# Issuing the x0 row writes and the id loads from ScalarE's queue

### What does this kernel compute?

```python
e = jnp.stack([tbl_0[ids[:, 0]], ..., tbl_38[ids[:, 38]]], axis=1)   # (B, 39, 16)
x0 = xk = e
for idx, (W, b) in enumerate(params):                      # three layers, 128 outputs each
    z = jnp.einsum('bhd,bkd,hks->bsd', x0, xk, W) + b[None, :, None]
    z = jax.nn.relu(z)
    if idx != n_layers - 1:
        half = z.shape[1] // 2
        xk = z[:, :half, :]
        direct.append(z[:, half:, :])
    else:
        direct.append(z)
z = jnp.sum(jnp.concatenate(direct, axis=1), axis=-1)
h = jnp.concatenate([z, dense_ctx], axis=1)
h = jnp.maximum(h @ W_top1 + b_top1, 0.0)
h = jnp.maximum(h @ W_top2 + b_top2, 0.0)
y = h @ W_top3
```

### What was edited?

The two pairs of writes of x0T move from SyncE's program to ScalarE's, each right behind the copy that fills its half, with a wait for that copy. The load of the next ids moves to ScalarE as well, behind the copy to embD. SyncE keeps the other transfers in the same order, with the same waits.

```diff
@@ sync
-            for g in range(HALVES):
-                sp.wait_ge(s_trout, g + 1)
-                write_x0(0, g)
             sp.wait_ge(s_x0w[0], 32)
             load_rot(0, 0)
...
-            sp.wait_ge(s_gather, 16 * FIELDS)
-            load_ids(1)
...
-                    if k == 2 and not last(b):
-                        sp.wait_ge(s_gather, gathered(b + 1))
-                        load_ids(b + 2)
-                        sp.wait_ge(s_trout, 3 * b + 4)
-                        write_x0(b + 1, 0)
...
                             load_bcB(nb, nk, q)
-                            if q == 0 and k == 2 and not last(b):
-                                sp.wait_ge(s_trout, 3 * b + 5)
-                                write_x0(b + 1, 1)
@@ scalar, fields_side_by_side
                 nc.scalar.activation(embD[:, :, :].rearrange("p d f -> p f d"), emb[:, :, :], ACT.Copy
                                      ).then_inc(s_embD, 1)
+                act.dma_start(ids_sb[:, :], ins["ids"][bass.ds(b * P + P, P), :]).then_inc(s_ids, 16)
+
+            def write_x0(b, g):
+
+                for odd in range(2):
+                    act.dma_start(x0_rows(0, b * BCOLS + (2 * g + odd) * CHUNK,
+                                          [[PITCH, FIELDS], [FIELDS * PITCH, COPIES], [1, CHUNK]]),
+                                 x0T[odd * FIELDS:(odd + 1) * FIELDS, g, :].unsqueeze(1).broadcast_to(
+                                     [FIELDS, COPIES, CHUNK])).then_inc(s_x0w[g], 16)
@@ scalar, transposed
                 nc.scalar.activation(x0T[:, g, :], misc[:2 * FIELDS, :], ACT.Copy).then_inc(s_trout, 1)
+                act.wait_ge(s_trout, n)
+                write_x0(b, g)
```

More of the change, by code:

```diff
@@ L281, in weights_of, with x0_rows @@
                 yield kind, raw[:rows, 2 * pos:2 * pos + tiles, :], slice(w, w + tiles), rows
+        def x0_rows(row, col, dims):
+            return bass.AP(tensor=x0_dram.tensor, offset=col + row * PITCH, ap=dims)
         def run(engine, body):
@@ L308, in load_dense @@
                 sp.dma_start(dense[:, :], ins["dense_ctx"][bass.ds(b * P, P), :]).then_inc(s_dense, 16)
-            def x0_rows(row, col, dims):
-                return bass.AP(tensor=x0_dram.tensor, offset=col + row * PITCH, ap=dims)
             def load_rot(b, k):
@@ L332, in load_bcB @@
                                      [[PITCH, P], [11 * PITCH, GROUP], [1, CHUNK]])).then_inc(s_bcB[q], 16)
[L334 to L340, removed]
             load_ids(0)
```

### Where does the old version spend its time?

How to read it: one execution, slowest core, us unless ns; L and a number is a source line. 1 busy time by engine, 2 the same in 40 slices (tenths; PEclk the granted TensorE clock), 3 DMA queues, 4 the chain that set the end, 5 groups by cost and what they waited for, 6 DMA issues and landing times.

```text
span 2709.0 us, 32846 instructions
## 1 busy us (share of the span) xinstructions
PE 2468.3 (91%) x8912; PEld 1636.4 (60%) x8912; DVE 2270.5 (84%) x2001; ACT 1457.0 (54%) x1737; POOL 2142.0 (79%) x1379
## 2 busy tenths in 40 slices
PE   0799989999998999999999999999989999999998
PEld 0465656656565666656656566666656656566665
DVE  0688879989888988889889788988889989888995
ACT  1455545655555555555645555555555645555553
POOL 5687878878787887878878787877878878788754
PEclk9999999999999999999999899999999999999998
DMA  3837646465555647555465555547456466555541
GB/s 101 277 114 240 200 159 214 137 235 198 196 187 189 203 149 242 179 191 201 144 236 190 188 195 191 203 147 241 161 191 218 126 231 213 169 199 188 206 159 47
DMA packets 277373, 504.63 MB, mean 186 GB/s; under 512 B 24688, under 2 KB 35408, under 8 KB 277088
## 3 DMA queue, kind: packets, MB, share of 16 engines
q1 hardware_dynamic: 256960, 499.02, 53.4%
q0 software_dynamic: 20384, 5.26, 1.9%
HBM read 478.64 MB, written 25.57 MB: 186 GB/s over the span
## 4 chain that ended last, share of the span: by engine, by line
PE 44%; issue 23%; POOL 23%; DMA 6%; DVE 2%; SPq 1%; ACT 1%; POOLq 0%; DVEq 0%; ACTq 0%
PE acc L756 40%; POOL loP L432 12%; POOL emb L422 9%; DMA bcB<-x_scratch 3%; DMA x_scratch<-x0T 2%; PE misc L789 1%; POOL sum L485 1%; PE misc L790 1%; DVE loD L693 1%; POOL sum L489 1%; DVE zP L681 0%; SPq L337 0%; DVE zD L685 0%; PE misc L769 0%; SPq L316 0%
## 5 line engine op out<-in xcount | busy, mean ns | idle before, releaser
L432 POOL TENSOR_TENSOR loP<-zP,hiP 128x1024 fp32r<-128x1024 f32 (+1 forms) x576 | 1377.1, 2396 | 386.6 <-ACT hiP L539 371.8
L756 PE MATMUL acc<-zF,wF 128*128 128x512 f32 (+2 forms) x1920 | 935.4, 607 | 23.6 <-DVE zF L678 23.6
L539 ACT ACTIVATE hiP<-zP 128x1024 fp32r<-128x1024 f32 (+1 forms) x576 | 602.7, 1057 | 538.5 <-DVE zP L681 526.9
L422 POOL DMA_INDIRECT emb<-in_tbl,ids_sb x637 | 608.8, 956 | 149.4 <-issue 122.4
L544 ACT ACTIVATE hiD<-zD 128x1024 fp32r<-128x1024 f32 x448 | 460.2, 1027 | 416.3 <-DVE zD L685 288.3
L756 PE MATMUL acc<-hiP,wL 128*128 128x512 f32 (+1 forms) x1152 | 540.3, 469 | 44.3 <-ACT hiP L539 44.3
L693 DVE TENSOR_TENSOR loD<-zD,hiD 128x1024 fp32r<-128x1024 f32 x448 | 547.0, 1221 | 16.9 <-ACT hiD L544 16.7
L756 PEld LDWEIGHTS acc<-zF,wF 128*128 128x128 f32 (+2 forms) x1920 | 367.7, 194 | 293.4 <-issue 246.5
L756 PE MATMUL acc<-loP,wH 128*128 128x512 f32 (+1 forms) x1152 | 430.8, 455 | 70.1 <-POOL loP L432 67.5
L756 PE MATMUL acc<-hiP,wH 128*128 128x512 f32 (+1 forms) x1152 | 458.6, 398 | 0.0
L681 DVE TENSOR_TENSOR zP<-bcB,xk 128x1024 f32<-128x1024 f32 x320 | 382.6, 1212 | 64.1 <-DMA bcB<-x_scratch 63.8
(11 more groups left out here) (47 smaller groups left out, 1627.1 us busy)
## 6 DMA issues: line engine op xcount, KB each, us to landing
bcB<-x_scratch SPq DMA_DIRECT2D x192, 1024.0 KB, 5.5
bcA<-x_scratch SPq DMA_DIRECT2D x128, 1024.0 KB, 9.4
rot<-x_scratch SPq DMA_DIRECT2D x64, 1792.0 KB, 7.6
x_scratch<-x0T SPq DMA_DIRECT2D x64, 390.0 KB
rep<-x_scratch SPq DMA_DIRECT2D x192, 78.0 KB
emb<-in_tbl,ids_sb POOLq DMA_INDIRECT x637
bcA<-in_w_rows SPq DMA_DIRECT2D x2, 1280.0 KB, 9.3
wt<-in_W_top SPq DMA_DIRECT2D x2, 512.0 KB, 11.0
```

Of the source, the lines that this page charges most:

```text
L422: pool.indirect_dma_start(emb[:, field, :], None, ins[f"tbl_{field}"][:, :], bass.IndirectOffsetOnAxis(ap=ids_sb[:, field:field + 1], axis ...
L432: nc.gpsimd.tensor_tensor(loP[:rows, n % RPL, :, :], zP[:rows, n % RPZ, :, :], hiP[:rows, n % RPH, :, :].bitcast(F32), ALU.subtract).then_ ...
L539: nc.scalar.activation(hiP[:rows, n % RPH, :, :], zP[:rows, n % RPZ, :, :], ACT.Copy).then_inc(s_hiP, 1)
L756: mm = nc.tensor.matmul(acc[:, stage_n % 2, :], w, x, start=begin and t == 0, stop=end and t == len(terms) - 1)
```

### What were the times without the change?

| what | before |
| --- | --- |
| median of 3 runs | 2703.98 us (2703.33 to 2707.79) |
| profiled execution, time | 2710.85 us |
| its span | 2709.0 us |
| TensorE matmul busy | 2468.3 us (91%) |
| VectorE busy | 2270.5 us (84%) |
| GpSimd busy | 2142.0 us (79%) |
| ScalarE busy | 1457.0 us (54%) |
| DMA moved | 504.63 MB, mean 186 GB/s |
| x_scratch<-x0T | 64 transfers, 390.0 KB each |
| bcB<-x_scratch | 192 transfers, 1024.0 KB each, 5.5 us to landing |

### Faster or slower?

The edit saved 1.6% of the run time.

The changed kernel took 2662.99 us (median of 4 runs, 2660.82 to 2666.91), the kernel before 2705.89 us (2703.33 to 2713.37, 4 runs). The ratio is 0.9839, 95% interval 0.9814 to 0.9863.

The account below looks back on a forecast made before the run. TensorE and VectorE set most of the time, but once a block VectorE waits for bcB loads behind the second write. Saving 15 x 2.4 = 36 us from 2705.89 us gave 2668 us, range 2648 to 2698.

Parts of the forecast that it names:

- the second group landing 2.4 us earlier in each of 15 blocks: Third to fourth step: moving the second write's 0.8 MB lets the second bcB group land earlier, 15 x 2.4 = 36 us.
- The first group stays bound by the first write and rot; the 4.3 us stay.: VectorE's wait for the first bcB group, 4.3 us a block, stays, perhaps with half a microsecond more.
- The prediction's way to the other side: Second write holds up first write's landing and rot by 2 us; ScalarE's 2.5 us issue reaches VectorE; 2741 us.
- ScalarE pays about 1.1 us per pair, and VectorE absorbs it.: ScalarE issues two write pairs, about 1.1 us each; the delay falls before the 4.3 us wait, so VectorE should absorb it.
- The ids: The ids' load, one issue on ScalarE, was never waited for; no gain was counted for it.
- the slack before the full stretch: On ScalarE's queue the second write starts near 1182 us, at DMA share 0.47 and 0.13, before 1.05 in 1190 to 1192.

### Why the time was right and its reasons half right

**The main cause.** Once a block of samples, between its third and fourth step, VectorE waited twice for groups of bcB (operand rows that are loaded from the scratch tensor), because the second half's write (0.8 MB) stood in SyncE's queue between the first and the second group. With that write issued ahead of the rot load, the groups come 2.8 us apart instead of 5.9, and the second wait is gone: 6.9 us instead of 53.1 in the whole run. With the write given back to SyncE's old place, and all else as changed, the kernel took 2710.37 us beside 2711.06 us for the kernel before, so all of the gain hangs on it. A second queue isn't needed for it: with the write moved up in SyncE's own order the kernel took 2681.78 us beside 2711.06 us, a bit more than half of the gain.

**Where the 43 us are.** The prediction had 36 us, all from the second group landing 2.4 us earlier in each of 15 blocks. That term was mis-sized: the second bcB product starts 1.1 us earlier after the copy of the first half (24.83 to 23.71 us on average), 15 x 1.1 = 17 us. The other 1.7 us of the 2.8 us by which a block became shorter, about 25 us in the run, come later, where no transfer is waited for: from the rot load for the next block's second step to the one behind it, 38.29 us became 36.35 us. The prediction had no term for that. It is TensorE's granted clock. In the block looked at each of the two long stops of TensorE brought some microseconds at 0.50 of full speed, with matmuls running in them, and that delay reached VectorE a step later, as longer waits for xk (123.4 us before, 101.3 us changed). The kernel before with spare matmuls in its two gaps, all transfers and VectorE's waits for them unchanged (62.2 and 54.2 us), had a granted clock of 0.991 instead of 0.969 in the profiles, waited 99.1 us for xk, had that later step at 36.43 us, and took 2686.21 us beside 2703.77 us. So the clock alone is worth 18 us there, 12 to 26 us by the interval of the ratio. The 25 us lie inside that, near its end; the spare matmuls have a price of their own, and the profiled execution of the kernel before was a slow one (2710.85 us, where its runs have a median of 2705.89). The exact split of the 43 us stays open. The Trainium skill, in "TensorE: Matmul & The Clock Gate", Part 1, says that the default state of TensorE is throttled and activity releases the throttle; the trace agrees as far as it shows granted clock 1.00 in steady work and 0.50 at the end of the long gaps and behind them. Its section "HAM oscillation — how this bites in real kernels" advises to restructure a loop that waits for transfers so that TensorE stays warm; here spare matmuls, another way to the same end, gained 18 us in the kernel before and nothing in the changed one (2662.47 us, ratio 0.9837 against 0.9839).

**"The first group stays bound by the first write and rot; the 4.3 us stay."** The wait stayed (63.8 to 61.9 us), by the balance of two moves that the prediction missed. The first product starts 2.0 us later after the copy (18.93 to 20.89 us), since the second write now runs ahead of it and beside the first; and VectorE reaches the place later too, since ScalarE made its high parts later. The bytes weren't taken out of the way, they were put in front of both groups instead of between them, and of the 2.4 us 1.1 came. The prediction's way to the other side, that the second write holds up the first one's landing and rot by 2 us, came true in part: rep was issued 0.4 us later after the copy and rot 1.0 us later (8.34 to 9.34). The Trainium skill, "DMA: Bandwidth & Descriptors", section "Issuing engines are not separate DMA queues", says that transfers of all issuing engines run on the same 16 DMA engines and interleave. The runs agree: with only the second write on ScalarE's queue and the first on SyncE's, the loads behind the first write were issued 7.89 us after the copy instead of 6.88, the second product started 24.30 us after it, and the kernel took 2679.77 us beside 2711.06 us. With both in ScalarE's queue it was 7.24 and 23.71 us. By its steps the whole difference between moving both writes (1.61%) and the second alone (1.08%) lies where bcB is waited for (84.9 us against 83.8 us a block), none in the step behind. That the common queue is the reason is the likely reading and no more: the ids moved with the first write.

**"ScalarE pays about 1.1 us per pair, and VectorE absorbs it."** The first pair took 0.80 us and the second 1.65 us in the block looked at, and VectorE's wait for the high parts that ScalarE makes rose by 21.1 us (16.7 to 37.8). It was absorbed in that the wait for the first group would have been longer without it. With both writes in SyncE's queue, back to back, and nothing on ScalarE, that wait was 93.4 us, with both products starting as in the changed kernel (20.94 and 23.75 us); TensorE stood over 5 us at a stretch, the granted clock was 0.976 against 0.986, and the kernel took 2681.78 us beside 2711.06 us. In the changed kernel TensorE stopped, in the block looked at, for 0.83 and 1.21 us by the issues and then 2.79 us for bcB. That ScalarE's delay is a help, by cutting one long stop into short ones, fits these numbers; no run isolated it.

**The ids.** The load and its place were rightly left out of the sum: with the ids and the first write alone on ScalarE the kernel took 2710.37 us beside 2711.06 us.

**What the bytes cost when they start late.** The prediction put the gain on the slack before the full stretch. With the second write issued by ScalarE 6.7 us after the first copy instead of 4.4, just ahead of rep, rot was issued 1.2 us later than in the changed kernel, VectorE's two waits for bcB were 115.6 us together, as in the kernel before (116.9), and the second product started 24.83 us after the copy, as in the kernel before. So 2.3 us of delay undid the earlier arrival. The kernel was still 0.64% faster (2692.75 beside 2711.06 us): both groups came nearly together and TensorE stopped once, its busy time was 21.4 us less for the same matmuls, and the step without a wait for transfers was 37.4 us instead of 38.29.

### What carries over to other kernels?

A small write in a queue of loads costs where it stands: put it ahead of the load that has to wait anyway, and try it in the same queue as the write that others wait for, behind it. When TensorE has gaps, price a gap by what follows it as well: two stops of 2 to 3 us with half-speed work behind each cost more here than one of about 5 us (2711.06 against 2692.75 us). When a step without any wait for data becomes shorter after a change elsewhere, look at the granted clock of the step before it.

### What did the runs show of the hardware that was not expected?

Spare matmuls (5 and 4 in each of 15 blocks, 2.3 and 1.9 us in the block looked at) made the kernel before faster by 0.7%. The first five of them alone made the changed kernel no faster, though the granted clock of the profiled runs rose in both, from 0.969 to 0.991 and from 0.986 to 0.992. With the first write and the ids alone on ScalarE the clock was 0.976 to 0.980 beside 0.968 to 0.974, and the time the same too (2710.37 beside 2711.06 us). So a higher mean clock isn't time by itself; that it pays only where TensorE is behind fits these runs.

A stop of TensorE of 2 to 3 us can be followed by several microseconds at half speed, and the clock falls now inside the gap and now behind it. In the kernel before TensorE stood from 1196.1 to 1198.9 us and from 1202.4 to 1204.7 us. The clock was 1.00 at first, fell 0.4 us before the end of the first stop, and 0.6 us behind the end of the second, with TensorE at work:

```profile
1198.50:1198.80 0.30, 0.00 (x0) 0.00 (x0) 0.30 (x1) 0.30 (x1) 0.00 (x0) 0.50 0.96 364
...
1204.70:1205.20 0.50, 0.50 (x2) 0.43 (x3) 0.50 (x1) 0.00 (x0) 0.00 (x0) 1.00 1.06 389
1205.30:1208.60 3.30, 3.30 (x6) 1.22 (x4) 3.30 (x4) 2.68 (x3) 1.71 (x1) 0.50 0.92 331
```

In the stop of 5.2 us of the kernel with both writes in SyncE's queue it fell 1.3 us before the end.

A pair of writes that ScalarE's queue issued took 0.80 us for the first half and 1.65 us for the second in the same block, where the first pair was still under way. Issued 6.7 us after the first copy, when the first pair had about landed, the second took 0.79 us.
